# Attention weights of a graph layer read from PSUM, messages and output products one slot earlier

## What was changed

The exponential of the shifted logits, `p`, is written twice by ScalarE: to `p_ps` in PSUM, for the message product, and next to the gathered rows as before, for the sum of the weights. This work moves from the end of slot 0 to a place between the exponential of mish and the copy of the selection. The message product (VectorE) reads the weights from `p_ps` and goes from lag 9 to lag 8; the output products go from lag 10 to lag 9; division by the sums, residual, layer norm and its refinement move up one slot as well. The penalty product (`pen_ps`) moves from slot 1 to slot 0, ahead of the transpose of the logits, and the second scan of slot 3 ahead of the message product. The small PSUM tiles share bank 3 in new places.

```diff
@@ -241,8 +241,9 @@
         lt_ps = pm[:, 2, 0:P]
         tcol_ps = pm[:, 2, P:P + 2 * TILES + 1]
         pen_ps = pm[:, 3, 0:P + 1]
-        carry_ps = pm[:, 3, P + 4:P + 6]
-        turned_ps = pm[:, 3, 2 * P:3 * P]
+        carry_ps = pm[:, 3, P + 2:P + 4]
+        turned_ps = pm[:, 3, P + 4:2 * P + 4]
+        p_ps = pm[:, 3, 2 * P + 4:2 * P + 4 + TILES * HEADS]
 
         g_logit_ps = z_ps[:, 0]
         g_dst_ps = z_ps[:, 1, 0, 0:P]
@@ -756,6 +757,14 @@
                         act.wait_ge(z_done, i.count(GROUPS, g + 1))
                         act.activation(e_buf[:, par, :, 0:cols], z_ps[:, par, :, 0:cols], ACT.Exp).then_inc(exp_done, 1)
 
+                    b = i.shift(-2)
+                    if g == 0 and b.exists:
+                        act.wait_ge(turned_done, b.count(1, 1))
+                        act.activation(p_ps, turned_ps[:, 0:TILES * HEADS], ACT.Exp)
+                        act.activation(s_buf[:, b.buf, :, D:ROW],
+                                       turned_ps[:, 0:TILES * HEADS].rearrange("p (j h) -> p j h", h=HEADS),
+                                       ACT.Exp).then_inc(p_done, 1)
+
                     j, h = behind(i, g, -2)
                     if j.exists:
                         act.wait_ge(selT_tr, j.count(GROUPS, h + 1))
@@ -767,8 +776,8 @@
                         act.activation(e_buf[:, par, :, 0:cols], e_buf[:, par, :, 0:cols], ACT.Square,
                                        bias=1.0).then_inc(sq_done, 1)
 
-                    b = i.shift(-4)
-                    if g == 0 and b.exists:
+                    b = i.shift(-3)
+                    if g == 3 and b.exists:
                         act.wait_ge(mv_done, b.count(1, 1))
                         act.activation(lnv[:, :], mv[:, 1:2], ACT.Ln, bias=eps_sb[:, 0:1]).then_inc(lnv_done, 1)
 
@@ -776,16 +785,9 @@
                         act.wait_ge(sq_done, i.count(GROUPS, g + 1))
                         act.activation(e_buf[:, par, :, 0:cols], e_buf[:, par, :, 0:cols], ACT.Ln,
                                        bias=1.0).then_inc(ln_done, 1)
-                    if g == 0 and b.exists:
+                    if g == 3 and b.exists:
                         act.wait_ge(lnv_done, b.count(1, 1))
                         act.activation(rs0[:, :], lnv[:, :], ACT.Exp, scale=-0.5).then_inc(rs0_done, 1)
-
-                    b = i.shift(-2)
-                    if g == 0 and b.exists:
-                        act.wait_ge(turned_done, b.count(1, 1))
-                        act.activation(s_buf[:, b.buf, :, D:ROW],
-                                       turned_ps[:, 0:TILES * HEADS].rearrange("p (j h) -> p j h", h=HEADS),
-                                       ACT.Exp).then_inc(p_done, 1)
 
                 def body(i):
                     for g in range(GROUPS):
@@ -926,23 +928,22 @@
                         last.then_inc(selT_tr, 1)
 
                     b = i.shift(-1)
-                    if g == 1 and b.exists:
-                        pe.wait_ge(steps_in[b.half], b.half_uses(32))
-                        if b.positive(1):
-                            pe.wait_ge(p_done, b.count(1))
-                        pe.sem_inc(pe_passed, 1)
-                        pe.matmul(pen_ps, rep[:, :], steps[:, b.half, :], start=True, stop=True).then_inc(pen_done, 1)
                     if g == 3 and b.exists:
                         pe.wait_ge(scan_done, b.count(1, 1))
                         pe.matmul(carry_ps[:, 0:1], from_before[:, :], fwd[:, P - 1:P], start=True, stop=True)
                         pe.matmul(carry_ps[:, 1:2], from_after[:, :], bwd[:, 0:1], start=True,
                                   stop=True).then_inc(carry_done, 1)
-                    b = i.shift(-2)
+                    b, a = i.shift(-2), i.shift(-1)
                     if g == 0 and b.exists:
                         pe.wait_ge(diff_done, b.count(1, 1))
+                    if g == 0 and a.exists:
+                        pe.wait_ge(steps_in[a.half], a.half_uses(32))
+                        pe.sem_inc(pe_passed, 1)
+                        pe.matmul(pen_ps, rep[:, :], steps[:, a.half, :], start=True, stop=True).then_inc(pen_done, 1)
+                    if g == 0 and b.exists:
                         pe.transpose(turned_ps, diff[:, :], ident[:, :]).then_inc(turned_done, 1)
 
-                    j, h = behind(i, g, 10)
+                    j, h = behind(i, g, 9)
                     if j.exists:
                         pe.wait_ge(msg_done, j.count(GROUPS, h + 1))
                         if h == 0 and j.positive(1):
@@ -1121,13 +1122,13 @@
                     if j.exists:
                         mish(j, h, 1 - par, 0)
 
+                    if g == 0 and fourth.exists:
+                        refine_a(fourth.count(1))
                     if g == 1 and fourth.exists:
-                        refine_a(fourth.count(1))
-                    if g == 2 and fourth.exists:
                         dve.wait_ge(y_free, fourth.count(1, 1))
                         scale_rows(fourth.buf, fourth.count(1))
 
-                    if g == 1 and fourth.exists:
+                    if g == 0 and fourth.exists:
                         refine_b(fourth.count(1))
 
                     j, h = behind(i, g, 1)
@@ -1139,21 +1140,21 @@
...
-                    if g == 2 and third.exists:
+                    if g == 1 and third.exists:
                         dve.wait_ge(acc_read, third.count(1, 1))
                         dve.wait_ge(x_in[third.buf], third.uses(16))
                         if fourth.exists:
                             dve.wait_ge(y_done, fourth.count(1, 1))
                         dve.tensor_tensor(yx[:, :], y[:, :], x_buf[:, third.buf, :], ALU.add).then_inc(yx_done, 1)
-                    if g == 3 and third.exists:
+                    if g == 2 and third.exists:
                         dve.wait_ge(yx_done, third.count(1, 1))
                         dve.bn_stats(stats[:, :], yx[:, :]).then_inc(stats_done, 1)
 
@@ -1168,22 +1169,27 @@
                                                      ALU.is_equal)
                         last.then_inc(sel_done, 1)
 
-                    j, h = behind(i, g, 9)
+                    if g == 3 and before.exists:
+                        dve.wait_ge(carry_done, before.count(1, 1))
+                        dve.tensor_tensor_scan(fwd2[:, :], pen_ps[:, 0:P], logit[:, :], carry_ps[:, 0:1],
+                                               ALU.add, ALU.max).then_inc(fwd2_done, 1)
+
+                    j, h = behind(i, g, 8)
                     if j.exists:
                         dve.wait_ge(p_done, j.count(1, 1))
-                        held = s_buf[:, j.buf, h:TILES:GROUPS, :]
-                        sent = held[:, :, 0:D].rearrange("p j (h c) -> p j h c", h=HEADS)
-                        dve.tensor_tensor(sent, sent, held[:, :, D:ROW][:, :, :, None].broadcast_to(
-                            [P, width(h), HEADS, HD]), ALU.mult).then_inc(msg_done, 1)
-
-                    if g == 1 and third.exists:
+                        sent = s_buf[:, j.buf, h:TILES:GROUPS, 0:D].rearrange("p j (h c) -> p j h c", h=HEADS)
+                        weights = p_ps.rearrange("p (j h) -> p j h", h=HEADS)[:, h:TILES:GROUPS, :]
+                        dve.tensor_tensor(sent, sent, weights[:, :, :, None].broadcast_to([P, width(h), HEADS, HD]),
+                                          ALU.mult).then_inc(msg_done, 1)
+
+                    if g == 0 and third.exists:
                         dve.wait_ge(rden_done, third.count(1, 1))
                         dve.tensor_tensor(y[:, :].rearrange("p (h c) -> p h c", h=HEADS),
                                           acc_ps[:, 0:D].rearrange("p (h c) -> p h c", h=HEADS),
                                           rden[:, :, None].broadcast_to([P, HEADS, HD]), ALU.mult).then_inc(acc_read, 1)
-                    if g == 1 and fourth.exists:
+                    if g == 0 and fourth.exists:
                         refine_d(fourth.count(1))
-                    if g == 3 and third.exists:
+                    if g == 2 and third.exists:
                         dve.wait_ge(stats_done, third.count(1, 1))
                         dve.sem_inc(dve_passed, 1)
                         dve.bn_aggr(mv[:, :], stats[:, :]).then_inc(mv_done, 1)
@@ -1194,10 +1200,6 @@
                         dve.tensor_tensor_scan(fwd[:, :], pen_ps[:, 0:P], logit[:, :], -BIG, ALU.add, ALU.max)
                         dve.tensor_tensor_scan(bwd[:, ::-1], pen_ps[:, 1:P + 1][:, ::-1], logit[:, ::-1], -BIG,
                                                ALU.add, ALU.max).then_inc(scan_done, 1)
-                    if g == 3 and before.exists:
-                        dve.wait_ge(carry_done, before.count(1, 1))
-                        dve.tensor_tensor_scan(fwd2[:, :], pen_ps[:, 0:P], logit[:, :], carry_ps[:, 0:1],
-                                               ALU.add, ALU.max).then_inc(fwd2_done, 1)
...
```

## The computation

```python
def gnn(nodes, senders, receivers, Wi, bi, Wj, bj, a_w, a_b):
    sent = jnp.einsum('ed,dhk->ehk', nodes[senders], Wi) + bi
    recv = jnp.einsum('ed,dhk->ehk', nodes[receivers], Wj) + bj
    x = mish(sent + recv)                       # x * tanh(softplus(x))
    logits = jnp.einsum('ehk,k->eh', x, a_w) + a_b
    maxs = jax.ops.segment_max(logits, receivers, num_segments=n)
    unnorm = jnp.exp(logits - maxs[receivers])
    denom = jax.ops.segment_sum(unnorm, receivers, num_segments=n)
    weights = unnorm / denom[receivers]
    messages = sent * weights[:, :, None]
    return jax.ops.segment_sum(messages, receivers, num_segments=n).reshape(n, -1)

x = layernorm(x + gnn(x, src, dst, Wi, bi, Wj, bj, a_w, a_b))
```

## Baseline

| | before |
|---|---|
| median of three runs | 2611.11 us |
| profiled execution, time / span | 2610.05 / 2608.4 us |
| TensorE (PE) busy | 2324.3 us, 89% |
| VectorE (DVE) busy | 2146.3 us, 82% |
| ScalarE (ACT) busy | 2054.6 us, 79% |
| GpSimd (POOL) busy | 1960.2 us, 75% |
| chain that ended last | POOL 50%, issue 22%, PE 11%, DVE 9%, DMA 4%, ACT 2% |
| mean granted clock of TensorE | 0.988 |

### Its profile

One profiled execution on the slowest core, in us unless ns is written; L12 is line 12 of the kernel. 1 busy time (PEld: TensorE's weight loads), 2 busy tenths in 40 slices (PEclk: granted clock), 3 DMA queues, 4 the chain that ended last, 5 costly groups with the idle time before them and its releaser, 6 DMA issues.

```text
span 2608.4 us, 61128 instructions
## 1 busy us (share of the span) xinstructions
PE 2324.3 (89%) x17807; PEld 1758.5 (67%) x17807; DVE 2146.3 (82%) x5603; ACT 2054.6 (79%) x3301; POOL 1960.2 (75%) x1829
## 2 busy tenths in 40 slices
PE   3996899899989899999899989998999899989997
PEld 2775666676666666666676667666766676667665
DVE  4885788888888888888888888888888888888886
ACT  1444988888888888888888888888888888888884
POOL 2666777777777777777777777777777777777772
PEclk8998999999999999999999999999999999999999
DMA  6886443433333333434333334333334334333431
GB/s 178 287 297 209 119 117 116 119 114 116 115 114 117 114 114 114 117 115 117 114 116 116 115 116 114 117 116 116 115 115 117 117 114 116 116 116 114 119 108 49
DMA packets 167573, 330.18 MB, mean 127 GB/s; under 512 B 46331, under 2 KB 92001, under 8 KB 167378
## 3 DMA queue, kind: packets, MB, share of 16 engines
q0 software_dynamic: 90208, 252.28, 32.0%
q1 hardware_dynamic: 77202, 76.35, 10.1%
HBM read 273.42 MB, written 56.64 MB: 127 GB/s over the span
## 4 chain that ended last, share of the span: by engine, by line
POOL 50%; issue 22%; PE 11%; DVE 9%; DMA 4%; ACT 2%; POOLq 1%; DVEq 0%; SPq 0%; ACTq 0%
POOL s_buf L657 50%; PE z_ps L848 4%; PE pm L951 3%; DMA s_buf<-sent_rows,src_i 2%; DVE s_buf L1176 2%; DVE sel L1167 1%; DVE h_buf L1112 1%; DVE e_buf L1139 1%; PE pm L903 1%; DMA received_rows<-rhl 1%; PE z_ps L888 1%; ACT e_buf L767 1%; PE pm L924 1%; PE z_ps L891 1%; PE z_ps L857 1%
## 5 line engine op out<-in xcount | busy, mean ns | idle before, releaser
L657 POOL DMA_INDIRECT s_buf<-sent_rows,src_i x1605 | 1841.0, 1147 | 495.8 <-issue 483.7
L951 PE MATMUL pm<-s_buf,sel 128*128 128x264 f32 x3210 | 807.3, 393 | 4.2 <-DVE y L1181 4.0
L1112 DVE SCALAR_TENSOR_TENSOR h_buf<-e_buf,z_ps 128x512 f32<-128x512 f32 (+1 forms) x856 | 537.0, 649 | 229.2 <-ACT e_buf L752 164.9
L951 PEld LDWEIGHTS pm<-s_buf,sel 128*128 128x128 f32 x3210 | 576.9, 190 | 96.4 <-DVE s_buf L1176 5.4
L888 PE MATMUL z_ps<-ident,s_buf 128*128 128x128 f32 x3210 | 503.8, 277 | 140.9 <-DMA s_buf<-sent_rows,src_i 94.9
L767 ACT ACTIVATE e_buf<-e_buf 128x1024 f32<-128x1024 f32 (+1 forms) x428 | 430.1, 1005 | 233.8 <-DVE e_buf L1139 229.0
L891 PE MATMUL z_ps<-selT,r_buf 128*128 128x512 f32 (+1 forms) x1712 | 587.1, 424 | 0.0
L888 PEld LDWEIGHTS z_ps<-ident,s_buf 128*128 128x128 f32 x3210 | 387.7, 141 | 295.6 <-issue 185.6
L1176 DVE TENSOR_TENSOR s_buf<-s_buf 128x1024 f32<-128x1024 f32 (+1 forms) x428 | 489.9, 1145 | 0.0
L752 ACT ACTIVATE e_buf<-e_buf 128x512 f32<-128x512 f32 (+1 forms) x856 | 468.1, 596 | 6.9
L757 ACT ACTIVATE e_buf<-z_ps 128x1024 f32<-128x1024 f32 (+1 forms) x428 | 411.1, 960 | 78.4 <-PE z_ps L891 78.0
(11 more groups left out here) (107 smaller groups left out, 1465.0 us busy)
## 6 DMA issues: line engine op xcount, KB each, us to landing
r_buf<-received_rows SPq DMA_DIRECT2D x107, 256.0 KB
s_buf<-sent_rows,src_i POOLq DMA_INDIRECT x1605
received_rows<-rhl POOLq DMA_DIRECT2D x98, 256.0 KB, 3.3
x_buf<-in_x_dram SPq DMA_DIRECT2D x106, 128.0 KB, 2.1
out_dram<-y_buf SPq DMA_DIRECT2D x106, 128.0 KB
sent_rows<-sr POOLq DMA_DIRECT2D x98, 128.0 KB, 3.1
xt<-in_x_dram SPq DMA_DIRECT2D x97, 128.0 KB, 3.5
sel<-dst_padded POOLq DMA_DIRECT2D x3, 781.5 KB, 5.9
```

The lines of the kernel that those rows point to most:

```text
L657: pool.indirect_dma_start(out=s_buf[:, k, t, 0:D], out_offset=None, in_=s_dram, in_offset=bass.IndirectOffsetOnAxis(ap=src_i[:, k, t:t + 1 ...
L951: last = pe.matmul(acc_ps, sel[:, j.buf, t, :], s_buf[:, j.buf, t, :], start=t == 0, stop=h == GROUPS - 1 and t + GROUPS >= TILES)
L1112: dve.scalar_tensor_tensor(h_buf[:, par, hf, 0:w], e_buf[:, par, hf, 0:w], 0.5, z_ps[:, par, hf, 0:w], ALU.subtract, ALU.mult).then_inc(h_ ...
```

## Forecast, written ahead of the run

The prediction took GpSimd's gathers to set the pace, with ScalarE close behind. Windows of 20.6 us, 1.25 us less in each of 107, saved 134 us, with some 5 us off the drain: 2475 us, range 2400 to 2560.

## Measured

The edit saved 1.7% of the run time.

The changed kernel takes 2567.77 us (2565.52 to 2570.52) against 2611.36 us before (medians of four runs each): a ratio of 0.9834, 95% interval 0.9817 to 0.9851. It is faster by about 43 us, 1.7% and a third of the 134 us that were forecast, and lies just above the range.

What follows compares the result with a forecast made beforehand.

Steps and rivals of the forecast that it cites:

- the 134 us that were forecast: Whole kernel: a saving of 1.25 us in each of 107 windows, 134 us.
- the gather said to lie inside a pair of VectorE operations with one input in PSUM: GpSimd gather during VectorE operations reading one input from PSUM: 0.94 us, against 1.95 us beside a message product.
- Size of the relief: GpSimd gathers: saving bounded at about 234 us, or 2.2 us a window, about 1.9 credited to the message products.
- mean less median: GpSimd gathers: 146 ns each, times 1605 gathers, taken to bound the saving at about 234 us.
- Time of a window once others set the pace: Window after the change: 20.6 us expected, as ScalarE's wait for the clipping can't vanish.
- ScalarE's wait for the transposed logits: Slot 0, before ScalarE copies the selection: a new wait, estimated at 0.5 us together with a second exponential.
- ScalarE's wait for the clipping: ScalarE before the change: 197.1 us over 87 windows, 2.3 us in each; expected to shrink but not vanish.
- the 19.6 forecast: ScalarE's window apart from its wait for the clipping: about 19.6 us.
- 1.25 us less in each of 107 windows, 134 us: All windows: each expected to take 20.6 us, 1.25 us less, times 107 windows, 134 us.
- Earlier slots: Messages and products one slot up: buffers freed earlier, which GpSimd hardly waits for, and a drain some 5 us shorter.
- The 5 us: Drain at the end of the kernel: shortened by some 5 us by moving messages and products up a slot.

## Looking back

### Why the prediction had the direction right and the size wrong

**What carried the gain.** The prediction said that a message product with both inputs in SBUF holds up the gathers, and that weights in PSUM would let them run. That is so: beside the product a gather takes 0.95 us after and 1.95 before (on average of all that begin inside one, 0.95 and 1.59), and with the earlier slots kept but the weights read from SBUF again the kernel takes 2657 us instead of 2568. The Trainium skill states it in "SBUF — State Buffer", section "Who interferes with whom": a VectorE instruction with two SBUF inputs contends with a GpSimd instruction that reads SBUF, and one with at most one SBUF input, outside the two-port modes, does not. The traces agree, by those 0.95 and 1.95 us. One reading was slightly off: the gather said to lie inside a pair of VectorE operations with one input in PSUM began in the pair and ended 0.15 us after it, which leaves the argument as it was.

**Size of the relief.** The time that shorter gathers save was bounded at 234 us, by mean less median of the gathers, and credited with 1.9 us a window. The gathers shortened by 267 us, 2.5 us a window. So mean less median was no upper bound: the median of 1007 ns had itself been lengthened, and the median after is 949. This error did not hurt, as GpSimd had more slack than the others could use (between 500 and 2350 us it now waits 217 us for output products).

**Time of a window once others set the pace.** Forecast at 20.6 us, from ScalarE's window less its wait for the clipping. Windows without a loop turn take 20.74 us on average. The number held to 0.1 or 0.2 us, but its terms did not, so part of this was luck. ScalarE's wait for the transposed logits in the first slot of a window was put at 0.5 us and is 0.8 (68.7 us in 85 windows). That left at most 0.5 us for ScalarE's wait for the clipping, which is 1.5 us in the kernel with VectorE's program written out straight (130.6 us in 89 windows of 20.73). Less these two waits (the one for the logits is 0.75 there) a window of that kernel is 18.5 us for ScalarE, not the 19.6 forecast. The 19.6 held, among others, a wait for TensorE's sums of sent and received rows, 0.7 us in each of the 87 windows before the change, which the list of the changed kernel no longer has:

```profile
ACT e_buf L757 <- PE z_ps L891: 57.0, 74, 1.2
```

No single engine holds the pace now: the chain of the changed kernel is 33% TensorE, 28% VectorE and 15% ScalarE.

**The step that failed: 1.25 us less in each of 107 windows, 134 us.** The prediction took every window as equal. But each engine's program is a loop of four windows, and every fourth window has its turn, the jump back to the start, where VectorE stands still for about 3.5 us, and takes 24.2 us on average. Before the change this cost nothing: GpSimd, which set the pace, gathered on, and the engines caught up in the next window (20.33 us). After it, TensorE, ScalarE and VectorE have no such slack, and each turn costs 3.5 us. This is the main cause of the shortfall, and the runs show it: with VectorE's program written out straight, the changed kernel takes 2490.4 us instead of 2567.8, while the kernel before, written out in the same way, takes 2607.7 us, the same as with its loop (2609.2). The missing 91 us (134 forecast less 43 measured) are thus 77 us of loop turns; the other 14 us are about 0.13 us in each of 107 windows, as the straight kernel averages 20.73 us a window between its 11th and 102nd against 20.6 forecast.

**What the prediction could have read.** The stall stood in the waits of the kernel before, between 500 and 2400 us: VectorE sat idle ahead of its mish product for "issue", 63.8 us in 22 times, up to 3.4 us, once per four windows.

```profile
DVE h_buf L1112 <- issue: 63.8, 22, 3.4
```

The Trainium skill, "Runtime: NRT & Kernel Launch", section "Instruction fetch mechanics", says that a taken branch whose target lies outside the window of instructions held forces a fetch before execution goes on. The stall fits that: it comes right behind the turn and goes when the branch goes. The pages of the profile count fewer packets on a queue that they call "instruction" once VectorE has no loop turn (first the changed kernel with the loop, then without; packets, MB):

```profile
q14 instruction: 137, 1.12, 0.1%
...
q14 instruction: 68, 0.56, 0.1%
```

The kernel before shows the same two counts. So 69 packets go with the loop of VectorE. That VectorE's stall is the wait for them, and not another cost of the branch, no run here shows.

**Earlier slots.** Moving the message and output products up a slot was priced at next to nothing, with a gain of some 5 us at the end. By itself, with the weights read from SBUF, the move makes the kernel 1.8% slower (2657 us), as GpSimd still sets the pace and its gathers take 1180 ns instead of 1147; with the PSUM operand that is gone. The 5 us did not come: from the last difference of logits and maxima to the end of the span it is 20.5 us before and 19.9 after. How much the earlier slots give beside the PSUM operand was not measured, as that operand was not tried in the old slots.

### What to carry to other kernels

When a change takes the pace away from one engine, look in the trace of before for stalls of the other engines that it hid, and above all for idle time with no releaser that recurs once per loop turn: here it cost nothing while GpSimd ran on through it, and 77 us once GpSimd no longer set the pace. Price the windows with the turn apart from those without, and once the pace lies elsewhere, the straight program is worth trying: here 43 us of gain became about 119 us (2609.2 to 2490.4). Where VectorE operations with two inputs in SBUF lengthen GpSimd's gathers and GpSimd sets the pace, one operand in PSUM is worth trying: here the operation kept its length, the gathers beside it went from 1.59 to 0.95 us on average, and ScalarE paid a second small write (0.26 us in each window).

### What the runs showed of the hardware that was not expected

VectorE stood still for about 3.5 us at each turn of a loop of four windows, and for about 1 us more shortly after. TensorE, ScalarE and GpSimd have the same kind of loop, and between 500 and 2350 us none of them shows an idle time with no releaser above 1.0 us (GpSimd's longest); one that lies behind a wait for another engine would not show. TensorE runs 17,807 matmuls in the whole kernel, VectorE 5,603 instructions. GpSimd's gathers lengthened from a mean of 1147 to 1180 ns when other engines' operations moved by a slot, with the same number of operations on every engine.
